# Reordering one attention iteration: transposition, projection, exponential and first norm across three engines

**Profiler page.** One profiled execution on the slowest core, in us unless ns is written; L12 is line 12 of the kernel. 1 busy time (PEld: TensorE's weight loads), 2 busy tenths in 40 slices (PEclk: granted clock), 3 DMA queues, 4 the chain that ended last, 5 costly groups with the idle time before them and its releaser, 6 DMA issues.

```text
span 520.3 us, 12904 instructions
## 1 busy us (share of the span) xinstructions
PE 395.2 (76%) x4099; PEld 291.3 (56%) x4099; DVE 307.5 (59%) x1037; ACT 291.1 (56%) x702; POOL 328.2 (63%) x524
## 2 busy tenths in 40 slices
PE   3478879898889989898989887321999889873960
PEld 2245556566556656665656544211998878763650
DVE  1765556676777576767676742332577657640672
ACT  2213665667576657576756575210899879730233
POOL 3702145578777777877787677743477777772652
PEclk9999998999999999999998887655799989995985
DMA  1388542132323222322230010071333333314351
GB/s 57 97 220 209 120 102 68 40 90 77 84 71 87 73 74 73 99 73 76 60 89 13 23 38 22 31 225 43 85 105 100 96 95 102 100 30 138 126 163 61
DMA packets 74143, 45.94 MB, mean 88 GB/s; under 512 B 12849, under 2 KB 69955, under 8 KB 74076
## 3 DMA queue, kind: packets, MB, share of 16 engines
q1 hardware_dynamic: 68668, 35.49, 25.8%
q0 software_dynamic: 4544, 8.44, 4.8%
q10 hardware_dynamic: 864, 1.19, 0.8%
HBM read 18.61 MB, written 14.28 MB: 63 GB/s over the span
## 4 chain that ended last, share of the span: by engine, by line
POOL 26%; PE 19%; issue 14%; DMA 12%; DVE 10%; ACT 9%; SPq 8%; DVEq 1%; ACTq 1%; POOLq 0%
POOL probs L605 4%; DMA results<-y_rows 4%; POOL sorted_rows L658 4%; POOL results L668 3%; ACT probs L700 3%; DMA q_stack<-zeros_bf 3%; PE M L1340 3%; PE M L1153 2%; DVE row_max L870 2%; PE S L1363 2%; POOL diag L627 2%; POOL yg L618 2%; PE G L1201 2%; PE S L1333 2%; SPq L496 2%
## 5 line engine op out<-in xcount | busy, mean ns | idle before, releaser
L870 DVE TENSOR_REDUCE row_max<-M 128x2 f32<-128x512 f32 (+1 forms) x192 | 127.1, 673 | 29.7 <-PE M L1157 28.2
L700 ACT ACTIVATE probs<-S 128x768 f32<-128x768 f32 x128 | 101.4, 806 | 24.3 <-PE S L1119 13.4
L668 POOL DMA_INDIRECT results<-y_rows x78 | 79.2, 1015 | 35.9 <-issue 21.5
L1153 PE MATMUL M<-k_stack,q_stack 64*128 64x128 bf16 (+1 forms) x512 | 71.7, 263 | 25.7 <-DVE row_max L870 24.6
L658 POOL DMA_INDIRECT sorted_rows<-x,row_no x64 | 63.7, 996 | 26.0 <-issue 20.1
L605 POOL TENSOR_SCALAR_AFFINE_SELECT probs<-probs 128x256 f32<-128x256 f32 x128 | 49.3, 411 | 46.9 <-ACT probs L700 46.4
L1058 DVE COPY probs<-experts 128x642 f32 x78 | 47.1, 605 | 23.9 <-DVE y_rows L1067 22.4
L1176 PE MATMUL O<-probs,diag 128*32 128x256 f32 (+1 forms) x1024 | 60.4, 359 | 0.6 <-DVE row_chosen L913 0.6
L1340 PE MATMUL M<-probs,hT 128*128 128x128 f32 x312 | 52.6, 293 | 7.8 <-DVE y_rows L1067 6.1
L1157 PE MATMUL M<-ident_fold,mask_m 64*128 64x128 bf16 (+1 forms) x384 | 57.7, 251 | 0.0
L1119 PE MATMUL S<-q_stack,k_stack 64*128 64x256 bf16 (+1 forms) x512 | 49.1, 258 | 8.4 <-DMA q_stack<-shift_t 8.4
(11 more groups left out here) (167 smaller groups left out, 759.2 us busy)
## 6 DMA issues: line engine op xcount, KB each, us to landing
q_stack<-diag SPq DMA_DIRECT2D x96, 64.0 KB
k_stack<-diag SPq DMA_DIRECT2D x96, 64.0 KB
rows<-sorted_rows SPq DMA_DIRECT2D x78, 64.5 KB, 2.0
xin<-in_L_attn_target_dram SPq DMA_DIRECT2D x16, 128.0 KB, 2.3
xres<-in_L_attn_target_dram SPq DMA_DIRECT2D x16, 128.0 KB, 2.5
q_stack<-results SPq DMA_DIRECT2D x8, 256.0 KB, 3.2
k_stack<-results SPq DMA_DIRECT2D x8, 256.0 KB, 3.9
out_dram<-probs SPq DMA_DIRECT2D x8, 256.0 KB, 2.4
```

What stands on the lines that cost most here:

```text
L668: pool.indirect_dma_start(results, bass.IndirectOffsetOnAxis(ap=y_rows[:, slot, D:ROW].bitcast(U32), axis=0), y_rows[:, slot, 0:D], None, ...
L700: act.activation(probs[:, n].rearrange("p (a q) -> p a q", a=2), S[n % 2][:, :].rearrange("p (a q) -> p a q", a=2)[:, :, 0:T + P], ACT.Exp ...
L870: dve.tensor_reduce(row_max[:, (r - 2) % R, a, g0:g0 + ng, half], M[a][:, :].rearrange("p (h k) -> p h k", h=ng), X, ALU.max).then_inc(m_r ...
L1153: pe.matmul(bank[:, j * keys:j * keys + keys], q_stack[rows, b, g0 + j, half * P:half * P + P], k_stack[rows, b, g0 + j, 0:keys], start=(j ...
```

**Starting point.**

| what | value |
|---|---|
| time, median of 3 | 523.1 us (522.29 to 527.64) |
| profiled execution | 522.04 us, its span 520.3 us |
| busy share of the span | PE 76%, POOL 63%, DVE 59%, ACT 56% |
| one iteration of the loop, 185.0 to 202.4 us (17.4 us): busy | PE 15.27, POOL 13.63, DVE 12.44, ACT 11.79 us |
| granted TensorE clock in that iteration | 1.00 of full speed |
| attention loop | to about 348 us of the span; then the expert tiles and the last norm |

**Task.**

```python
x = L0_attn_target                                   # (16, 256, 128)
# attention, 16 heads of 8
q, k, v = split(target @ w_qkv)
attn = softmax(q @ k.T / sqrt(8), causal)
y1 = layernorm(attn @ v @ w_proj + b_proj + target) * ln_gamma + ln_beta
x = layernorm(x + y1)
# experts: top 2 of 14 by softmax(x @ gate_w.T)
moe = sum over the 2 of w * (gelu(x @ w1[e] + b1[e]) @ w2[e] + b2[e])
x = layernorm(x + clip(x + moe, -100, 100))
```

**Modification.** Four moves, with no instruction added or taken away. On TensorE, in step 1, the turn of the input goes from behind the maxima units 1 and 2 to between them; in step 2 the projection goes from behind the maxima units 3 and 4 to ahead of them. On ScalarE `yn` goes from the end of step 1 to step 2, behind that step's exponential and the copy `part_h`. On VectorE the statistics of `ys`, and their aggregation, each go behind one more reduction of maxima.

```diff
@@ ScalarE
-                    if u == 1 and on(t - 5):
+                    if u == (0 if early(t) else 2) and on(t):
+                        act.wait_ge(qk_ready, t + 1)
+
+                        if t >= R:
+                            act.wait_ge(stacked[r], stack_count(t - R))
+                        act.copy(part_h[:, r], G[:, :].rearrange("p (w q) -> p w q", w=2)).then_inc(h_split, 1)
+                    if u == 2 and on(t - 5):
 
                         act.wait_ge(centred, t - 4)
                         for i in range(TT):
                             last = act.activation(yn[:, i], y[:, i], ACT.Identity, bias=centre1[:, i:i + 1], scale=rstd[:, i:i + 1])
                         last.then_inc(yn_done, 1)
-                    if u == (0 if early(t) else 2) and on(t):
-                        act.wait_ge(qk_ready, t + 1)
-
-                        if t >= R:
-                            act.wait_ge(stacked[r], stack_count(t - R))
-                        act.copy(part_h[:, r], G[:, :].rearrange("p (w q) -> p w q", w=2)).then_inc(h_split, 1)
@@ VectorE
                 reduce(5)
+                reduce(6)
                 if on(t - 5):
                     dve.wait_ge(ys_done, t - 4)
                     for i in range(TT):
                         dve.bn_stats(stats2[:, i], ys[:, i]).then_inc(stats2_done, 1)
-                reduce(6)
+
+                reduce(7)
                 if on(t - 5):
                     after(dve, centred2, t - 5)
                     wait_apart(dve, stats2_done, (2 * TT) * (t - 5) + TT)
                     for i in range(TT):
                         dve.bn_aggr(moments2[:, i], stats2[:, i]).then_inc(stats2_done, 1)
-
-                reduce(7)
@@ TensorE
-                    if on(t - 2):
-                        for i in m_units(u):
-                            maxima(t, r, i)
-                    if u == 1 and on(t) and not early(t):
-                        turn_x(t, r, lap)
+                    if u == 2 and on(t) and not early(t):
+                        project(t, r)
+                    for i in m_units(u) if on(t - 2) else ():
+                        if i == 2 and on(t) and not early(t):
+                            turn_x(t, r, lap)
+                        maxima(t, r, i)
@@
-                    if u == 2 and on(t) and not early(t):
-                        project(t, r)
```

More of the change, by code:

```diff
@@ L717, in body @@
                         act.copy(part_h[:, r], G[:, :].rearrange("p (w q) -> p w q", w=2)).then_inc(h_split, 1)
+                    if u == 2 and on(t - 5):
+                        act.wait_ge(centred, t - 4)
+                        for i in range(TT):
+                            last = act.activation(yn[:, i], y[:, i], ACT.Identity, bias=centre1[:, i:i + 1], scale=rstd[:, i:i + 1])
+                        last.then_inc(yn_done, 1)
                     if u == (0 if early(t) else 3) and on(t):
```

**Estimate beforehand.** The prediction took GpSimd to set the attention loop's pace of 17.4 us, with one wait of 1.68 us. Eleven or so iterations at 1.0 us are 11 us, the rest stays: predicted 512.0 us, range 507.5 to 518.5.

**Outcome.** Change in run time: -3.4%.

| | before | after |
|---|---|---|
| median of 10 runs | 525.74 us (521.64 to 531.13) | 507.41 us (504.39 to 509.78) |
| profiled execution, its span | 522.04, 520.3 us | 505.63, 503.9 us |
| GpSimd's idle time ahead of its masks (L605), whole kernel | 46.9 us | 27.4 us |
| TensorE's idle time ahead of the maxima (L1153), whole kernel | 25.7 us | 6.3 us |

The ratio is 0.9656, with a 95% interval of 0.9611 to 0.9702: faster by 18.1 us of 525.74. It leaves out the slowest run of the kernel before, 531.13 us, which fell in a slow state. The median after lies 0.1 us under the lower end of the forecast range.

The account below looks back on a forecast made before the run.

Parts of the forecast that it names:

- 1.1 of the 1.68 us: GpSimd's wait ahead of the mask: 1.68 us off, but yg still needs yn behind part_h, so 1.1 us kept.
- the projection has to come early: TensorE's projection starts behind the scores, about 185.0 instead of 186.40, so yg starts near 187.8 instead of 188.93.
- counted it as help: On VectorE the sixth reduction of the maxima no longer stands behind the statistics of ys; no size of its own.
- The other side: Two maxima units, about 1 us later, hold up VectorE: +0.3 us in each of 12 iterations, 527 us; slower 0.04.
- eleven or so iterations at 1.0 us, 11 us: The attention loop: eleven or so iterations each get 1.0 us shorter, 11 us in all.
- 0 to the start and the rest: Outside the loop: the start, the routing, the expert and the last stage stay as they were.

**Why the prediction was right.**

**The main cause.** In the kernel before, GpSimd stood idle 1.68 us in every full iteration, at full clock 17.42 us long: it had finished the centre of the first norm and wanted to mask a pair of exponentials, but ScalarE held the exponential behind `yn`, which waited for that same centre. The change takes 1.1 us of it away: from the third full iteration on, at full clock, one took 17.41 to 17.45 us before and takes 16.31 to 16.38 us after, and ten of them give 12.3 of the 16.4 us between the two profiled spans. Neither half of the change does it. With ScalarE's new order alone the iteration took 17.50 us, with TensorE's alone 17.42 us, with both (and VectorE as before) 16.30 to 16.38 us.

That GpSimd sets the pace shows in one iteration at full clock of each kernel. The table has its length, GpSimd's busy time in it, its waits for results of ScalarE (ahead of the mask, of `yg` and of `part_l`), and what is left, all in us:

| kernel | iteration | busy | waits | rest |
|---|---|---|---|---|
| before | 17.43 | 13.66 | 1.68 | 2.09 |
| ScalarE's new order alone | 17.51 | 13.63 | 1.78 | 2.10 |
| TensorE's new order alone | 17.42 | 13.65 | 1.68 | 2.09 |
| only `yn` moved, behind the exponential and ahead of `part_h` | 17.21 | 13.68 | 0.28 + 1.15 | 2.10 |
| whole change but VectorE's moves | 16.38 | 13.72 | 0.33 + 0.25 | 2.08 |
| whole change | 16.32 | 13.73 | 0.28 + 0.23 | 2.08 |

The rest is the same 2.1 us of short gaps in all six, so the iteration is as long as GpSimd's own work and gaps, plus the wait that the orders of the other engines leave it.

**How much of the wait is kept.** The prediction said 1.1 of the 1.68 us, since `yn` now stands behind `part_h`, and that behind the projection. The iteration lost 1.09 us: 1.68 - 0.28 - 0.23 = 1.17, less the 0.08 us by which GpSimd's busy time grew. The total came out better than its parts. The forecast had `yg`, GpSimd's product behind `yn`, 1.1 us earlier and no wait behind it; counted from the start of the iteration it came 1.4 us earlier (2.63 instead of 4.04 us), and a wait of 0.23 us ahead of `part_l`, which the forecast did not have, took a part back. That the projection has to come early was right as well: with the exponential first and the projection late, the wait reappeared as 1.78 us ahead of `yg` (with `yn` last) or 1.15 us ahead of `part_l` (with `yn` ahead of `part_h`). All these follow from each engine keeping its written order. The Trainium skill says so in "PSUM — Partial Sum Buffer", section "Engine vs sequencer instructions": the queues of ScalarE, VectorE and GpSimd are strict FIFO. The trace agrees: the scores for the late exponential were computed from 184.64, and it ran at 187.33, right behind `yn`.

**VectorE's moves.** The prediction counted it as help that a reduction of maxima no longer stood behind the statistics of `ys`. It helps TensorE (4.9 us less waiting over the kernel) and, as far as the runs show, nothing else: with VectorE's order as before and the rest changed the kernel took 507.26 us, ratio 0.9617 to the 527.23 us of the kernel before in those runs, against 0.9656 with VectorE's moves, intervals overlapping. GpSimd's waits were nearly the same in both, 0.58 and 0.51 us in the iterations of the table.

**The other side.** The feared way was that the two maxima units behind the projection hold up VectorE and make its chain the new loop. It did not come about: VectorE waited 0.46 us before the first of them, and the iteration shrank.

```profile
194.60 0.69 DVE L870 TENSOR_REDUCE row_max<-M 128x2 f32<-128x512 f32 x1 [0.46 <-PE M L1157]
```

**The sum, which was too small.** The mechanism was right; the size was not. The term "eleven or so iterations at 1.0 us, 11 us" came out well for the full iterations: nine of the ten lost 9.9 us together, 1.10 each (the eleventh lies in the drain). The prediction gave 0 to the start and the rest, and the change was 18.1 us. That 512.0 us still lies only 4.6 us from the measured median is in part luck: the forecast started from 523.1 us, the median of three runs, and ten runs put the kernel before at 525.74. Three items make up most of what the profiles show beyond the term.

First, one full iteration of the kernel before had a mean granted clock of 0.91: 1.00 for most of it, 0.54 and 0.61 in the two stretches of 2 us from 168 to 172, close to the lower of TensorE's two levels, 1.2 of 2.4 GHz. It took 18.67 us; its counterpart ran at 1.00 and took 16.32 us, 2.35 us less. To the clock go 18.67 - 17.42 = 1.25 us of that, and the trace shows where: GpSimd waited its 1.68 us as ever, and then 1.22 us more for `part_m`, which hangs on the projection.

```profile
169.52 0.77 POOL L605 TENSOR_SCALAR_AFFINE_SELECT probs<-probs 128x256 f32<-128x256 f32 x2 [1.68 <-ACT probs L700]
...
173.00 1.15 POOL L627 TENSOR_TENSOR diag<-rest,diag 128x512 bf16<-128x512 f32 x1 [1.22 <-ACT diag L720]
```

Second, the drain of the loop gave 2.2 us. The same circle of centre, `yn` and exponential stands in three of its four iterations. The kernel before waits 1.68 us ahead of the mask in each, the changed one 0 ahead of the mask and 0.27 or 0.28 ahead of `yg`. That alone would give 4.2 us, by these waits. But in one drain iteration of the changed kernel, at a granted clock of 0.80 against 0.90 before, a later mask waited 2.46 us for its exponential:

```profile
275.30 0.77 POOL L605 TENSOR_SCALAR_AFFINE_SELECT probs<-probs 128x256 f32<-128x256 f32 x2 [1.68 <-ACT probs L700]
```

```profile
281.72 0.77 POOL L605 TENSOR_SCALAR_AFFINE_SELECT probs<-probs 128x256 f32<-128x256 f32 x2 [2.46 <-ACT probs L700]
```

Whether the new order or the clock makes that wait is not separated. With ScalarE's order alone the drain took 3.6 us less than before, in part at higher clocks.

Third, the interval ahead of the first full iteration gave 1.3 us, at a clock of 0.92 against 0.84. How much of it is the order and how much the clock is not separated: with ScalarE's order alone that interval took only 17.74 us, at a clock of 1.00, but it began 3 us later, behind a start at 0.76.

About 1.7 us of the difference between the timed runs (18.1) and the profiled spans (16.4) are in none of these items. The profiled execution of the kernel before was one of its faster ones, 3.7 us under the median of 525.74, that of the changed kernel 1.8 us under its own; what made the other runs of the kernel before slower was not shown.

**TensorE alone was slower.** With its two moves alone the kernel took 530.35 us, 0.7% more than the kernel before (527.23 us in the same runs), although its iterations at full clock were no longer (17.42 us). Its profile has six of ten full iterations at a lowered clock, in an execution slower than its median. Why, stays open. The turn's new place was run only together with the projection's, so what it is worth by itself was not tried.

**What to carry to other kernels.**

Look for a circle: an engine that waits for an instruction which stands, on another engine, behind one that waits for the first engine's own last result. Its remedy is to reorder, but ask at once what the reordered instruction will wait for next, and move that too. A wait that only moves gives nothing: here each half of the change alone left the full iteration where it was, and together they gave 1.1 us of 17.4. And count the iterations that fill and drain the pipeline, where the same wait stands without its usual neighbours.

**What the runs showed of the hardware.**

The engine with the most busy time did not set the pace. TensorE was busy 15.4 us of a 17.4 us iteration and GpSimd 13.65 us, yet taking 4.9 us of waiting off TensorE's maxima left the time where it was (507.41 against 507.26 us), and taking 1.17 us of waiting off GpSimd shortened the iteration by 1.09. TensorE counts as busy while a matmul is in its pipeline. The rest of GpSimd's idle time is in small gaps, such as 0.30 us between two indirect DMAs.

An iteration limited by GpSimd still grows when TensorE's clock falls: at a mean granted clock of 0.91 it took 18.67 instead of 17.42 us, with TensorE busy 16.94 instead of 15.4 us and GpSimd waiting 1.22 us more, and at 0.83 (with TensorE's moves alone) 20.13 us. The fall in the kernel before, to 0.54 in the stretch from 168 to 170 us, came after 10 us (158 to 168) in which TensorE was busy 9.0 us and its longest wait was 0.38 us.
